# A third head, earlier values and no matmuls of zeros in a single-core attention block

## The chip, the cores and the metric
The kernel runs on one core of one Trainium2 chip. The metric is the device time of one execution in microseconds, the median of several runs. TensorE's clock has two levels in this trace, 2.4 GHz (granted clock 1.00) and 1.2 GHz (0.50).

## The reference, cut to what matters
```
x: (32, 256, 32, 32) f32                       # 32 images, 256 channels, 1024 tokens
h   = group_norm(x, 8 groups) * norm_w + norm_b
qkv = einsum(h, qkv_w) + qkv_b                 # 1x1 convolution to q, k, v
attn = softmax(q k^T / 16)                     # 1024 x 1024 per image, over keys
h   = attn v
out = x + einsum(h, proj_w) + proj_b
```

## The kernel before, in words
Weights are folded first. The key and query weights make one matrix M, so scores are (M n) times n, where n is the normalised image; the value and projection weights make one matrix W2, so the projection needs no pass of its own. M and W2 are scaled by a power chosen from their largest entry: `spread_largest` puts each partition's largest value on a diagonal, one matmul (`largest_everywhere`) spreads it over all partitions, `scale_from` makes the factor. Every product of floats is done as three f16 products (`split_product`, L711): high by high, high by low, low by high. So each tensor (n, t = M n, v = W2 n, the probabilities p) exists as a high part, made by ACT, and a low part, made by DVE (POOL for n from the second image on).

One slot g is one tile of 128 queries; there are 32 x 8 = 256 slots. For a slot TensorE makes 12 matmuls of 512 columns (`scores`), one value projection of 6 matmuls of 257 columns for the next slot (`v_piece`; the 257th column is the query term that completes the logit), and in four slots of eight 6 matmuls of 512 columns for t (`t_piece`). DVE takes the row maximum (`maximum`), forms the shift (`top_logit`, `logit_shift`), ACT the exponent with its row sum (`exponent`), DVE the inverse, ACT and DVE p_hi and p_lo. SP issues two DMA transposes per slot. Four slots are one half H. The weighted sum of a half (`values`) is 4 parts of 12 matmuls of 512 columns, one part a slot, and needs the transposes of all four tiles; `result` adds it to x on DVE; SP stores an image when both halves are done.

Everything is in program order on each engine, with semaphores between them. The order is written out by hand: `LAG = 7` starts the values of half H in slot 4H + 7; `T_AT`, `STATS_AT`, `GROUP_AT`, `NORMALISE_AT` and `HIGH_AT` say in which slot of an image the t pieces and the next image's statistics and normalisation stand. `uses` lists, in order, what goes into the two PSUM banks ps_x; each use waits until the one two places back has been read (`evacuated`). Scores alternate between two PSUM tiles ps_s, so scores(g) wait for exponent(g - 2).

The head: M's product (L804 to L813, done at `m_done`), W2's product (L821), M's scale, the first 128 columns of t (`first`), scores(0), W2's scale and parts, v(0, 0), the other 384 columns of t's first half, then the slots. Before and between, `keep_busy` (L697) issues 3, 5, 6 and 8 matmuls of zeros that nothing reads. The statistics of image 0 are DVE's (`channel_stats`, L435), W2 stays in PSUM until it has been scaled.

Of the kernel before, what the change touches and what calls it, by code (L numbers as in the profile page):

```python
# [6 lines left out]
def attention_program(nc, x, small, norm_wb, qkv_w, proj_w_t, out):  # L7
# [5 lines left out]
    P = 128  # L13
# [14 lines left out]
    SLOTS = B * QT  # L28
    HALVES = 2 * B
# [3 lines left out]
    LAG = 7  # L33
    END = 4 * (HALVES - 1) + LAG + 5

    T_AT = {1: (0, 0, 1), 2: (0, 1, 1), 5: (1, 0, 0), 6: (1, 1, 0)}
    STATS_AT = {0: 0, 1: 1}
    GROUP_AT = 1  # L40
    NORMALISE_AT = 2
    HIGH_AT = {2: 0, 3: 1}
    LOAD_AT = 1

# [6 lines left out]
    pieces, uses = {}, []  # L51
# [6 lines left out]
    will_make("first")  # L58
    will_make("v", 0, 0)
    for m in range(CK):  # L60
        will_make("t", 0, m, 0, bank=False)
    for g in range(SLOTS):
        b, i = divmod(g, QT)
        if i in T_AT and b + T_AT[i][0] < B:
            will_make("t", b + T_AT[i][0], T_AT[i][1], T_AT[i][2], bank=(b > 0))
        if g + 1 < SLOTS:
            will_make("v", *divmod(g + 1, QT))
# [3 lines left out]
    with ctx:  # L71
# [31 lines left out]
        bv = sb("bv", [P, CK], f32)  # L103
        m_hi = sb("m_hi", [P, CK, C], f16)
        m_lo = sb("m_lo", [P, CK, C], f16)
        w2_hi = sb("w2_hi", [P, CK, VW], f16)
        w2_lo = sb("w2_lo", [P, CK, VW], f16)
        rowmax = sb("rowmax", [P, 2, CK], f32)
# [51 lines left out]
        zeros_ready = sem("zeros_ready")  # L160
# [9 lines left out]
        w2_done = sem("w2_done")  # L170
        bout_done = sem("bout_done")
# [14 lines left out]
        gstep = sem("gstep")  # L186
        wide_ready = sem("wide_ready")
# [39 lines left out]
        def t_place(b, m, h):  # L227

            if (b, h) == (0, 0):
                return slice(P, HALF), ps_o[m][:, 0:HALF - P]  # L230
            if b == 0 or (b, h) == (1, 0):
                return slice(h * HALF, (h + 1) * HALF), ps_o[m][:, :]
            return slice(h * HALF, (h + 1) * HALF), bank_of("t", b, m, h)[:, :]

        SPANS = (slice(0, P), slice(P, HALF), slice(HALF, N))
# [5 lines left out]

        def part_at(g):

            H, k = divmod(g - LAG, 4)
            return (H, k // 2, k % 2) if g >= LAG and H < HALVES else None

        def result_at(g):

            H, k = divmod(g - LAG - 2, 4)
            return (H, k // 2) if g >= LAG + 2 and k % 2 == 0 and H < HALVES else None  # L250

        @block.sync
        def _(sp):
# [25 lines left out]

            for g in range(END):  # L280
                b, i = divmod(g, QT)
                if 1 <= g <= SLOTS:
                    transpose(g - 1)
                if i == LOAD_AT and b + XRING - 2 < B:
                    load(b + XRING - 2)
                for of in ((g,) if g < SLOTS - 1 else (g - 1, g) if g == SLOTS else ()):
                    H, k = divmod(of - LAG - 4, 4)
                    if k == 0 and 0 <= H < HALVES - 1 and H % 2 == 1:
                        sp.wait_ge(res_ready, CK * (H + 1))
                        sp.dma_start(out_v[H // 2], ximg[:, (H // 2) % XRING, :, :]).then_inc(stored[(H // 2) % XRING], 16)  # L290
# [10 lines left out]
        def _(pool):  # L301
# [27 lines left out]

            for b in range(1, B):  # L330
# [3 lines left out]
                if b == 1:  # L334
                    add_bias(0)
# [3 lines left out]
        def _(act):  # L339
# [5 lines left out]
            def split_high0(s):  # L345

                act.wait_ge(nbias_ready, 1)
                for c in range(CK):
                    last = nc.scalar.activation(n_hi[:, 0, c, SPANS[s]], ximg[:, 0, c, SPANS[s]], ACT.Identity,
                                                bias=nbias[:, c:c + 1], scale=rstd[:, c:c + 1])  # L350
                last.then_inc(nhi0[s], 1)
# [29 lines left out]
            nc.scalar.activation(nwb[:, :, :].rearrange("p s c -> p (s c)"), ps_x[1][:, 0:2 * C], ACT.Copy).then_inc(nwb_ready, 1)  # L381
            split_high0(0)
            act.wait_ge(factor_ready, 1)
            for k in range(CK):
                nc.scalar.activation(m_hi[:, k, :], m_place(k), ACT.Copy, scale=fcols[:, 0, k:k + 1]).then_inc(mhi_ready, 1)
            split_high0(1)
            act.wait_ge(piece_done, pieces["first",] + 1)
            act.wait_ge(tbias_ready, 1)
            for m in range(CK):
                last = nc.scalar.activation(t_hi[:, 0, m, 0:P], bank_of("first")[:, m * P:(m + 1) * P], ACT.Identity,  # L390
                                            bias=tbias[:, m:m + 1])
            last.then_inc(piece_hi, 1)
            split_high0(2)
            act.wait_ge(factor_ready, 2)
            for k in range(CK):
                nc.scalar.activation(w2_hi[:, k, 0:C], w2_place[:, k, :], ACT.Copy,
                                     scale=fcols[:, 1, k:k + 1]).then_inc(w2hi_ready, 1)

            for g in range(SLOTS + 1):
                b, i = divmod(g, QT)  # L400
                if g < SLOTS:
                    v_high(b, i)
                if g == 0:
                    for m in range(CK):
                        t_high(0, m, 0)
                if g >= 1:
                    probability_high(g - 1)
                if g < SLOTS:
                    exponent(g)
                    if i in T_AT and b + T_AT[i][0] < B:  # L410
                        t_high(b + T_AT[i][0], T_AT[i][1], T_AT[i][2])
                    if i in HIGH_AT and b + 1 < B:
                        split_high(b + 1, HIGH_AT[i])

        @block.vector
        def _(dve):
# [58 lines left out]
            def query_term(b, k):  # L475

                dve.wait_ge(piece_hi, pieces["v", b, k] + 1)
                V.tensor_scalar(dquery[:, k:k + 1], bank_of("v", b, k)[:, C:VW], dconst[:, :], unscale[:, 0:1],  # L478
# [408 lines left out]
```

## Time and profile before

| what | value |
|---|---|
| median of 3 runs | 1703.59 us (1703.25 to 1704.04) |
| the profiled execution's own time | 1703.9 us |
| its span | 1702.2 us |
| TensorE busy | 1686.5 us, 99% |
| DVE busy | 1294.4 us, 76% |
| ACT busy | 856.1 us, 50% |
| granted TensorE clock, mean | 0.996 |

The span is from the first to the last instruction of the program. An engine's busy time is a sum over stages with different limits; where TensorE waits is told by the views of its waits and by the windows. A matmul's shown duration is longer than the distance to the next one's start, since they are pipelined.

### The profile page before, as it was taken

The numbers are of one execution on the slowest core, as the hardware profiler recorded it, in microseconds if no ns is written. First come the engines' busy times: TensorE is split into PE (matmuls) and PEld (weight loads), VectorE is DVE, ScalarE is ACT, GpSimd is POOL, SyncE is SP. The second block draws the span as 40 slices with busy tenths as digits, with TensorE's granted clock in tenths as the row PEclk, the third lists the DMA queues.
The fourth block names the chain that finished last, engine by engine and source line by source line (L and its number), as shares of the span: only waits on it lengthen the run. The fifth ranks groups of instructions, "written<-read, shape, count | busy, mean of one in ns | idle before, by whom it ended". The sixth has DMA issues, their size and how long they took to land.

```text
span 1702.2 us, 23336 instructions
## 1 busy us (share of the span) xinstructions
PE 1686.5 (99%) x8548; PEld 840.8 (49%) x8548; DVE 1294.4 (76%) x2814; ACT 856.1 (50%) x1229; POOL 258.4 (15%) x164
## 2 busy tenths in 40 slices
PE   8899999999999999999999999999999999999999
PEld 4444445544444544544444544454454544444454
DVE  6877777777777787777777777877777777778764
ACT  3555545555455554455554455544555544555542
POOL 0211101111011111011111111110111110111100
PEclk8999999999999999999999999999999999999999
DMA  2656565555665555555566555555655556555555
GB/s 80 116 110 133 126 131 121 121 106 130 128 133 108 108 131 126 129 128 115 105 134 126 135 108 110 126 129 125 135 104 108 137 124 136 106 117 120 105 106 117
DMA packets 559363, 203.94 MB, mean 120 GB/s; under 512 B 541969, under 2 KB 542225, under 8 KB 559250
## 3 DMA queue, kind: packets, MB, share of 16 engines
q1 hardware_dynamic: 559104, 202.45, 56.1%
q8 instruction: 69, 1.13, 0.3%
q14 instruction: 44, 0.36, 0.1%
q10 hardware_dynamic: 146, 0.01, 0.0%
HBM read 34.61 MB, written 33.55 MB: 40 GB/s over the span
## 4 chain that ended last, share of the span: by engine, by line
PE 98%; DVE 1%; ACT 1%; issue 0%; DVEq 0%
PE ps_s L711 38%; PE ps_x L711 19%; PE ps_o L781 13%; PE ps_o L783 13%; PE ps_o L782 13%; PE ps_o L711 0%; DVE negmax L483 0%; ACT prob L365 0%; PE ps_s L804 0%; PE ps_x L697 0%; DVE t_lo L466 0%; PE ps_x L796 0%; PE ps_s L821 0%; ACT t_hi L356 0%; DVE norm L460 0%
## 5 line engine op out<-in xcount | busy, mean ns | idle before, releaser
L373 ACT ACTIVATE p_hi<-prob,inverse 128x1024 f16<-128x1024 f32 x256 | 294.0, 1148 | 401.8 <-DVE inverse L507 401.8
L365 ACT ACTIVATE prob<-ps_s,shift,unscale 128x1024 f32<-128x1024 f32 x256 | 308.2, 1204 | 259.0 <-DVE shift L496 259.0
L711 PE MATMUL ps_s<-n_hi,t_hi 128*128 128x512 f16 x1024 | 389.6, 380 | 5.6 <-DVE t_lo L466 2.5
L483 DVE TENSOR_REDUCE negmax<-ps_s 128x1 f32<-128x1024 f32 x256 | 312.3, 1220 | 108.3 <-PE ps_s L711 108.3
L711 PE MATMUL ps_s<-n_hi,t_lo 128*128 128x512 f16 x1024 | 389.5, 380 | 0.0
L711 PE MATMUL ps_s<-n_lo,t_hi 128*128 128x512 f16 x1024 | 389.4, 380 | 0.0
L781 PE MATMUL ps_o<-pt_hi,v_hi 128*128 128x512 f16 (+1 forms) x1024 | 387.2, 378 | 0.0
L782 PE MATMUL ps_o<-pt_lo,v_hi 128*128 128x512 f16 (+1 forms) x1024 | 387.2, 378 | 0.0
L783 PE MATMUL ps_o<-pt_hi,v_lo 128*128 128x512 f16 (+1 forms) x1024 | 387.2, 378 | 0.0
L512 DVE SCALAR_TENSOR_TENSOR p_lo<-prob,inverse,p_hi 128x1024 f16<-128x1024 f32 x256 | 327.8, 1280 | 1.2 <-ACT p_hi L373 1.2
L311 POOL TENSOR_TENSOR n_lo<-norm,n_hi 128x1024 f16<-128x1024 f32 x62 | 132.0, 2129 | 322.4 <-ACT n_hi L343 322.4
L478 DVE TENSOR_SCALAR dquery<-ps_x,dconst,unscale 128x1 f32<-128x1 f32 x256 | 69.0, 270 | 145.2 <-ACT v_hi L360 144.9
L306 POOL TENSOR_TENSOR rstd<-var,mhalf 128x2 f32<-128x2 f32 x32 | 22.2, 693 | 1032.7 <-DVE var L454 1032.7
L466 DVE SCALAR_TENSOR_TENSOR t_lo<-ps_x,tbias,t_hi 128x512 f16<-128x512 f32 x122 | 91.7, 751 | 91.2 <-ACT t_hi L356 91.2
L711 PEld LDWEIGHTS ps_s<-n_hi,t_lo 128*128 128x128 f16 x1024 | 100.5, 98 | 121.7 <-issue 1.3
L782 PEld LDWEIGHTS ps_o<-pt_lo,v_hi 128*128 128x128 f16 x1024 | 100.2, 98 | 120.1
L781 PEld LDWEIGHTS ps_o<-pt_hi,v_hi 128*128 128x128 f16 x1024 | 100.2, 98 | 120.1
L783 PEld LDWEIGHTS ps_o<-pt_hi,v_lo 128*128 128x128 f16 x1024 | 100.2, 98 | 120.0
L711 PEld LDWEIGHTS ps_s<-n_hi,t_hi 128*128 128x128 f16 x1024 | 100.4, 98 | 101.7 <-issue 3.2
L711 PEld LDWEIGHTS ps_s<-n_lo,t_hi 128*128 128x128 f16 x1024 | 100.5, 98 | 94.1 <-issue 1.0
L711 PE MATMUL ps_x<-w_hi,n_hi 128*128 128x257 f16 x512 | 141.0, 275 | 3.5 <-DVE w_lo L645 3.5
L711 PE MATMUL ps_x<-w_hi,n_lo 128*128 128x257 f16 x512 | 140.5, 274 | 0.0
(112 smaller groups left out, 1717.9 us busy)
## 6 DMA issues: line engine op xcount, KB each, us to landing
ximg<-in_x SPq DMA_DIRECT2D x31, 1024.0 KB, 5.3
out<-ximg SPq DMA_DIRECT2D x31, 1024.0 KB, 4.8
pt_hi<-p_hi SPq DMA_TRANSPOSE x256, 3.0
pt_lo<-p_lo SPq DMA_TRANSPOSE x256, 3.1
ximg<-in_x SPq DMA_DIRECT2D x2, 512.0 KB, 5.5
out<-ximg SPq DMA_DIRECT2D x3, 256.0 KB, 3.6
wqk<-in_qkv_w SPq DMA_DIRECT2D x1, 512.0 KB, 4.3
wv<-in_qkv_w SPq DMA_DIRECT2D x1, 256.0 KB, 6.0
```

What stands on the lines that cost most here:

```text
L306: G.tensor_tensor(rstd[:, :], var[:, :], mhalf[:, :], ALU.pow).then_inc(rstd_ready, 1)
L311: G.tensor_tensor(n_lo[:, b % 2, :, at], norm32[:, :, at], n_hi[:, b % 2, :, at], ALU.subtract).then_inc(nlo_ready, 1)
L365: nc.scalar.activation(prob[:, j, :], ps_s[g % 2][:, :], ACT.Exp, bias=shift[:, j:j + 1], scale=unscale[:, 0:1], accum_out=rowsum[:, j:j + ...
L373: nc.scalar.activation(p_hi[:, j, :], prob[:, j, :], ACT.Copy, scale=inverse[:, j:j + 1]).then_inc(phi_ready, 1)
L466: V.scalar_tensor_tensor(out=t_lo[:, b % 2, m, keys], in0=bank, scalar=tbias[:, m:m + 1], in1=t_hi[:, b % 2, m, keys], op0=ALU.add, op1=AL ...
L478: V.tensor_scalar(dquery[:, k:k + 1], bank_of("v", b, k)[:, C:VW], dconst[:, :], unscale[:, 0:1], ALU.add, ALU.mult).then_inc(dq_ready, 1)
L483: V.tensor_reduce(negmax[:, g % GT:g % GT + 1], ps_s[g % 2][:, :], AX.X, ALU.max, negate=True).then_inc(max_ready, 1)
L512: V.scalar_tensor_tensor(out=p_lo[:, j, :], in0=prob[:, j, :], scalar=inverse[:, j:j + 1], in1=p_hi[:, j, :], op0=ALU.mult, op1=ALU.subtra ...
L711: last = T.matmul(dst, lhs(k), rhs(k), start=(n == 1), stop=(n == 3 * chunks))
L781: T.matmul(dst, vh, pt_hi[:, r, k, columns], start=(k == 0), stop=False)
L782: T.matmul(dst, vh, pt_lo[:, r, k, columns], start=False, stop=False)
L783: last = T.matmul(dst, vl, pt_hi[:, r, k, columns], start=False, stop=(k == QT - 1))
```

## The change
- All `keep_busy` calls and the memory fill for them go.
- `FIRST = 2 * P`: the first piece of t has 256 columns for two query tiles, one PSUM bank and one semaphore step for each of its two column blocks; the rest of the first half has 256.
- Channel 0's statistics of image 0 are made on ACT (`chunk_stats`: sum, then sum of squared differences), channel 1's stay on DVE.
- ACT normalises spans 0 and 1 ahead of m_hi. W2 is copied from PSUM to SBUF (`w32`) by ACT, and its row maxima and parts are taken from the copy. `scale_from` reads ps_x[1].
- The query terms of tiles 0 and 1 come from 12 one-column matmuls ahead of scores(1); scores(0) and scores(1), their maxima and exponent(0) and (1) stand ahead of W2's parts; then v(0, 0), v(0, 1), v(0, 2).
- In slots 2 to 4 the value projection of the next slot is issued before the t pieces. Image 0's schedule moves: t's second half in slot 2, statistics in slots 3 and 4, normalisation in slot 5, the next image's t in slots 6 and 7.
- Values of half H start in slot 4H + 5 for H < 8, 4H + 6 for H < 16, 4H + 7 beyond; their parts alternate between the two channel blocks, except in the last half. Results and stores follow.
- POOL adds the output bias to image 0 first.

```diff
-    LAG = 7
-    END = 4 * (HALVES - 1) + LAG + 5
-    T_AT = {1: (0, 0, 1), 2: (0, 1, 1), 5: (1, 0, 0), 6: (1, 1, 0)}
+    FIRST = 2 * P
+    START = [4 * H + (5 if H < 8 else 6 if H < 16 else 7) for H in range(HALVES)]
+    END = START[-1] + 5
+    for H in range(HALVES):
+        order = [(0, 0), (1, 0), (0, 1), (1, 1)] if H < HALVES - 1 else [(0, 0), (0, 1), (1, 0), (1, 1)]
+        for k, (c, part) in enumerate(order):
+            PARTS[START[H] + k] = (H, c, part)
+            if part == 1:
+                RESULTS[START[H] + k + 1] = (H, c)
+    def schedule(b):
+        if b == 0:
+            return dict(t={2: [(0, 0, 1), (0, 1, 1)], 6: [(1, 0, 0)], 7: [(1, 1, 0)]}, stats={3: 0, 4: 1}, group=4,
+                        normalise=5, high={5: 0, 6: 1})
...
 ACT
+            def chunk_stats():
+                act.wait_ge(x0_loaded[0], 16)
+                nc.scalar.activation(norm32[:, 0, :], ximg[:, 0, 0, :], ACT.Copy, accum_out=xsum[:, :]).then_inc(astep, 1)
+                act.wait_ge(astep, 1)
+                nc.scalar.activation(nmean[:, :], xsum[:, :], ACT.Copy, scale=-1.0 / N).then_inc(astep, 1)
+                act.wait_ge(chan_clear, 1)
+                nc.scalar.activation(chan[:, 0:1], xsum[:, :], ACT.Copy, scale=1.0 / N)
+                act.wait_ge(astep, 2)
+                nc.scalar.activation(norm32[:, 0, :], ximg[:, 0, 0, :], ACT.Square, bias=nmean[:, :],
+                                     accum_out=xsquare[:, :]).then_inc(astep, 1)
...
+            chunk_stats()
             split_high0(0)
+            split_high0(1)
             act.wait_ge(factor_ready, 1)
...
+            act.wait_ge(w2_done, 1)
+            nc.scalar.activation(w32[:, :, :], w2_place, ACT.Copy).then_inc(w32_ready, 1)
+            exponent(0)
+            for m in range(CK):
+                t_high(0, m, 0)
+            probability_high(0)
+            exponent(1)
             act.wait_ge(factor_ready, 2)
             for k in range(CK):
-                nc.scalar.activation(w2_hi[:, k, 0:C], w2_place[:, k, :], ACT.Copy,
+                nc.scalar.activation(w2_hi[:, k, 0:C], w32[:, k, :], ACT.Copy,
...
 DVE
             maximum(0)
+            for k in range(FIRST // P):
+                query_term(0, k)
+            top_logit(0)
+            logit_shift(0)
+            maximum(1)
+            top_logit(1)
+            logit_shift(1)
             scale_from(1)
...
+            for m in range(CK):
+                t_low(0, m, 0)
+            invert(0)
+            scale_inverse(0)
             for k in range(CK):
                 dve.wait_ge(w2hi_ready, k + 1)
...
 TensorE
-            pe.wait_ge(zeros_ready, 1)
-            keep_busy(3)
-            keep_busy(5)
-            keep_busy(6)
             largest_everywhere(0)
-            keep_busy(8)
...
+            scores(0)
+            pe.wait_ge(dcol_ready, 1)
+            for k in range(FIRST // P):
+                at = slice(k * P, (k + 1) * P)
+                last = split_product(bank_of("query_terms")[:, k:k + 1],
+                                     lambda c: n_hi[:, 0, c, at], lambda c: n_lo[:, 0, c, at],
+                                     lambda c: w2_hi[:, c, C:VW], lambda c: w2_lo[:, c, C:VW], CK)
+            last.then_inc(terms_done, 1)
+            pe.wait_ge(w32_ready, 1)
+            scores(1)
+            largest_everywhere(1)
+            for m in range(CK):
+                t_piece(0, m, 0)
+            for k in range(FIRST // P + 1):
+                v_piece(0, k)
```

## Rows read from the trace of the kernel before

**Rows 1.** The page: engines (busy us, share), two groups, the chain, a DMA's landing.
```profile
PE 1686.5 (99%) x8548; PEld 840.8 (49%) x8548; DVE 1294.4 (76%) x2814; ACT 856.1 (50%) x1229; POOL 258.4 (15%) x164
...
PE 98%; DVE 1%; ACT 1%; issue 0%; DVEq 0%
...
L466 DVE SCALAR_TENSOR_TENSOR t_lo<-ps_x,tbias,t_hi 128x512 f16<-128x512 f32 x122 | 91.7, 751 | 91.2 <-ACT t_hi L356 91.2
...
ximg<-in_x SPq DMA_DIRECT2D x2, 512.0 KB, 5.5
```

**Rows 2.** Waits of TensorE, whole span: us in total, times, longest.
```profile
PE ps_x L711 <- DVE w_lo L645: 3.5, 1, 3.5
PE ps_s L711 <- DVE t_lo L466: 2.5, 2, 2.2
```

**Rows 3.** Windows: stretch, its length, each engine's busy us (instructions), granted clock, DMA.
```profile
28.00:29.00 1.00, 0.00 (x0) 0.00 (x0) 0.75 (x2) 0.58 (x2) 0.00 (x0) 0.67 0.00 0
30.00:31.00 1.00, 1.00 (x6) 0.63 (x5) 0.00 (x0) 0.24 (x1) 0.00 (x0) 0.50 0.06 16
35.00:36.00 1.00, 0.69 (x5) 0.36 (x4) 0.79 (x2) 1.00 (x2) 0.00 (x0) 0.92 0.00 0
52.00:53.00 1.00, 1.00 (x4) 0.39 (x3) 0.68 (x1) 0.29 (x1) 0.00 (x0) 0.62 0.27 51
55.00:56.00 1.00, 1.00 (x6) 0.47 (x5) 1.00 (x1) 1.00 (x1) 0.97 (x1) 0.68 0.00 0
80.00:90.00 10.00, 10.00 (x52) 4.84 (x51) 8.89 (x18) 4.86 (x8) 0.00 (x0) 1.00 0.78 107
```

**Rows 4.** Timeline of TensorE, 7 to 19 us: start, duration, engine, line, operation.
```profile
7.31 3.76 PE L804 MATMUL ps_s<-wks,wqk 128*128 128x257 f32 x8 [0.23 <-DVE wks L547]
...
12.32 1.97 PE L821 MATMUL ps_s<-wpt,wv 128*128 128x256 f32 x8
...
15.43 0.38 PE L790 MATMUL ps_o<-spread,ones 128*128 128x128 f32 x2
...
18.69 0.22 PE L711 MATMUL ps_x<-n_hi,m_hi 128*128 128x128 f16 x1 [1.15 <-DVE m_lo L616]
```

**Rows 5.** Timeline of ACT and DVE, 14 to 19 us.
```profile
14.14 0.88 ACT L349 ACTIVATE n_hi<-ximg,nbias,rstd 128x128 f16<-128x128 f32 x2 [8.67 <-DVE nbias L603]
...
16.83 0.84 ACT L385 ACTIVATE m_hi<-ps_s,fcols 128x256 f16<-128x256 f32 x2 [1.81 <-DVE fcols L584]
...
17.55 1.29 ACT L349 ACTIVATE n_hi<-ximg,nbias,rstd 128x384 f16<-128x384 f32 x2
17.67 0.87 DVE L616 SCALAR_TENSOR_TENSOR m_lo<-ps_s,fcols,m_hi 128x256 f16<-128x256 f32 x2
```

**Rows 6.** Timeline, 27 to 36 us.
```profile
27.74 0.84 ACT L396 ACTIVATE w_hi<-ps_s,fcols 128x256 f16<-128x256 f32 x2 [6.16 <-DVE fcols L584]
...
29.27 0.38 PE L711 MATMUL ps_x<-w_hi,n_hi 128*128 128x257 f16 x1 [3.46 <-DVE w_lo L645]
...
35.08 1.20 ACT L365 ACTIVATE prob<-ps_s,shift,unscale 128x1024 f32<-128x1024 f32 x1
```

**Rows 7.** Timeline of DVE, 36 to 49 us.
```profile
36.63 1.28 DVE L435 BATCH_NORM_STATS2 stats<-ximg 128x6 f32<-128x512 f32 x2
...
46.04 0.27 DVE L478 TENSOR_SCALAR dquery<-ps_x,dconst,unscale 128x1 f32<-128x1 f32 x1
...
46.82 1.22 DVE L483 TENSOR_REDUCE negmax<-ps_s 128x1 f32<-128x1024 f32 x1
...
48.46 1.28 DVE L512 SCALAR_TENSOR_TENSOR p_lo<-prob,inverse,p_hi 128x1024 f16<-128x1024 f32 x1
```

**Rows 8.** Tile pt_lo: from a transpose's issue to its landing, all 256.
```profile
DMA to landing us min/median/max: 3.0/3.1/5.2
```

**Rows 9.** Timeline of TensorE behind its last wait: two matmuls of scores(6).
```profile
63.78 0.38 PE L711 MATMUL ps_s<-n_hi,t_hi 128*128 128x512 f16 x1
64.00 0.38 PE L711 MATMUL ps_s<-n_lo,t_hi 128*128 128x512 f16 x1
```

## The prediction of the change

> **What bounds the kernel now.** First the page's engine table and chain: the tensor engine is busy 99% of the span and 98% of the chain lies on it [rows 1]. So the time is the tensor engine's work plus what it loses by idling or by running at half clock. Then its waits, to see where it idles: the longest are 3.5 and 2.2 us [rows 2], and every one lies before 63.8 us; in the stretch from 80 to 90 us it is full at full clock [rows 3], and the same holds to the last 20 us. Third the clock column: 0.50 stands in 30 to 35 us, and part of the stretches around 28 and 53 us is at it, so a second loss is work at 1.2 GHz [rows 3]. Last the timeline of the first 64 us, to learn which chain feeds those waits.
>
> I express the loss as time passed minus matmul work done at full clock. Steady starts are 0.216 us apart for 512 columns [rows 9] and 0.110 us for 257 columns. When scores(6) starts at 63.78 us [rows 9], done are 72 score matmuls (15.53), 7 value projections of 6 (4.63), the first tile (0.66), its remainder (1.94) and 18 t matmuls (3.88): 26.64 us. Loss: 63.78 - 26.64 = 37.14 us. Behind that point nothing waits, and the last slots keep their plan (the last half starts at slot 259 in both kernels), so the change is decided by this one number. Total matmul work is the same in both: the first tile grows from 128 to 256 columns and its remainder shrinks by as much. The zeros are no useful work, so removing them saves only what queued behind them.
>
> **The head, up to the first scores.** The zeros did not lift the clock for the matrix product: 8 matmuls of 257 columns took 3.76 us, against 1.97 us for 8 of 256 a little later, so the first ran at half rate in spite of the eight zeros before it [rows 4]. I therefore leave its time alone; it ends the chain that DVE's row maxima wait for, at 12.5 us. Moving channel 0's statistics to ACT takes about 1.1 us from DVE there: ACT can start when the image half has landed (1.3 + 5.1 = 6.4 us; median of both halves in [rows 1]), and two 1024-element passes at 1.2 + 0.2 us [rows 6] and three tiny ones end near 10.1, against 11.19 before. It is hidden behind the product: priced at nothing. The row maxima start at 12.5 and the group statistics take 1.3, so ACT may be 1.1 us later than 10.1 at no cost, and each microsecond beyond costs one.
>
> The largest-value matmul stood behind six zeros and started at 15.43 [rows 4]. Now it follows the value-weight product directly (12.32 + 1.97 = 14.3), with its input ready on DVE at 14.03. So the scale is ready about 1.1 us earlier, 15.7 instead of 16.8 [rows 5]. But ACT now has four 256-wide normalisations ahead of m_hi: a pair took 0.88 at 128 and 1.29 at 384 [rows 5], so 1.09 at 256 (estimate between them); 14.14 + 2.15 = 16.25. m_hi 0.84, m_lo half a microsecond behind: first-tile matmuls at 17.7 instead of 18.69. That is 1.0 gained.
>
> Now the clock. TensorE idles from 14.7 to 17.7 where 14 zeros stood (busy 1.46 + 1.89 us). What such a gap does was seen before the change: 3.5 us of idle behind the first scores [rows 2, 6] left the engine at 0.50 from about 28.3 until 35.2 [rows 3]. So the first tile's 12 matmuls of 256 columns take 1.3 us (full clock) to 2.6 us (half). I take full for one column block and half for the other, 1.9 us. Evacuating by block: t_hi near 20.3, t_lo 20.8, the second low half of the normalised image (now behind it on DVE) 21.45. Scores(0) start at 21.5; before 20.95. Half 0 at half clock takes 2.6 us. Half 1 needs DVE's low part of 512 tokens (1.03 + 1.25 us behind 21.4, so 23.8): 24.05. With 0.9 us more at half clock it ends at 25.9. So the gain of 1.0 is gone and 0.3 lost.
>
> The query terms are 12 one-column matmuls with a weight load each. No row shows their form; the nearest, 4 float matmuls per 0.58 us, gives 1.7 for 12, and the first tile's start distance of 0.055 gives 0.66. I take 0.7, since the type is the same. Scores(1) 26.5 to 29.25; DVE has the maximum(0) at 26.0 to 27.15, the shift at 28.2, ACT the exponent at 28.25 instead of 35.08 [rows 6]. That is the real gain of the change: softmax runs ahead while W2 is made.
>
> **The price: value weights come late.** DVE: maximum(1) 29.3 to 30.5, shift 31.0, scale 31.9, two t_low 32.85, inverse 33.15. ACT queues p_hi(0) (1.15) and exponent(1) (1.2) ahead of w2_hi, which starts at 35.4. In the trace w2_hi started at 27.74 and the first projection at 29.27, 1.53 later [rows 6]. So v(0,0) starts at 36.95, 7.7 us later than before, and TensorE idles from 30.8 to then: 6.1 us, the longest hole of all. Behind it the clock is low; rows show 3.4 us (52.2 to 55.7) and 6 us (29.3 to 35.2) of work at half rate behind idling [rows 3]. I take 3.4: v00 and v01 take 1.3 each and v02 1.1, scores(2) 40.6 to 43.2. Before, scores(2) were at 40.45: about level. With the longer one it is 1.3 us later.
>
> **The fill.** From here DVE sets the pace. One slot from maximum to p_lo is 48.46 - 46.82 = 1.64 [rows 7], p_lo 1.26 to the next start, query term, low values and inverse 46.82 - 46.04 = 0.78, one channel's statistics 1.48 [rows 7]. From maximum(2) at 43.4: slot 2 = 1.64 + 0.88 (bias fold, 35.75 to 36.63) + 1.26 + 0.52 + 1.35 (two t_low at 0.75 [rows 1], overlapping by 0.07 each) = 5.65; slot 3 = 0.26 + 1.64 + 1.26 + 0.52 + 1.48 = 5.15; slot 4 to the end of p_lo(3) = 0.26 + 1.64 + 0.1 + 1.28 = 3.3. That is 57.5. A transpose lands 3.1 us later [rows 8]: 60.6. The first values (half 0, now slot 5) wait for it, while scores(5) end at 56.4. So TensorE idles 4.2 us once more, and starts the values at half clock: 8 matmuls at 0.427 instead of 0.216, 1.7 lost.
>
> **The sum.** At 60.6 done are 72 score matmuls (15.53), 6 projections (3.97), 12 of 256 columns twice (2.59), 12 t matmuls (2.59): 24.68. Loss 35.9 + 1.7 = 37.6, against 37.14: +0.5 us. The span becomes 1702.7. The profiled execution took 1703.9 with a span of 1702.2, and the median is 1703.59, 0.3 below it; so the median becomes **1704.1 us**. Moved DMAs: the store of an image goes two slots earlier in the first halves, behind transposes nobody waits for in a hurry; priced at nothing, with 1.1 us a half as the bound below.
>
> **Steady part.** Values five slots behind need the transposes of tile 4H+3 just in time. From the end of scores(4H+4) to the values TensorE has 2.6 + 0.66 + 2.6 + 1.3 = 7.15 us of other work; DVE needs 0.1 + 1.64 + 1.28 and the transpose 3.1, 6.15. Slack 1.0, so no wait. The two empty value slots (37 and 70) move work and remove none. On POOL the bias of image 0 now stands ahead of image 1's deviation: it starts when the bias is ready near 56.3 and takes half of the 6.5 us that four such passes took before, so it is done by 59.6, before image 1's variance (60.4): nothing; if the bias came a microsecond later it would still be hidden. Queued behind the new wait for the float copy of W2 on TensorE are scores(1), but ACT makes that copy by 21.7, five microseconds early.
>
> **A rule of the Trainium skill against the change.** The trace shows 0.50 behind each of the idle stretches named, and none is behind a zero matmul [rows 3]. The Trainium skill, "TensorE: Matmul & The Clock Gate", section "Why this matters for your kernels", advises against idle gaps between bursts of matmuls, since the clock falls to its lower level behind them. By that rule all three holes above end at 1.2 GHz, the first one included: the first tile then takes 2.6 us, some 0.6 more than in the sum, 1704.7. The trace agrees with it behind the 3.5 us wait.
>
> **Rivals.**
> A: slower. The clock rises late in the head, because eight zeros no longer precede the products. Place: the small products before 12.5 us and the value-weight product, 1.15 + 0.58 + 1.97 us at full rate. At half rate they add 3.7; less the 0.5 to 0.7 that ACT's order hides, +3.1: 1707.2. It decides once the value-weight product takes over 3 us. For: the zeros were real load. Against: the 3.76 us row, dense by itself, precedes the rise.
> B: slower. Just-in-time values stall. Landing reached 5.2 us at most against 3.1 [rows 8], which overshoots the slack by 1.1; at 3 to 7 of the first eight halves, +3 to +8: 1707 to 1712. Against: loads and stores are issued in slots 1 and 5, away from tiles 3 and 7.
> C: faster. The holes cost less: first tile at full clock (-0.6), W2 chain 1 us shorter, values at full clock (-1.7) and a little shorter fill: loss 33.7, 1700.2 at the best, about 1701.5 as its middle.
> D: Square takes another activation table than Exp. The page has one load of 1.28 us only; two more, one ahead of statistics, move them from 10.1 to 11.4, still hidden: no change. The Trainium skill, "ScalarE: Activation LUTs", section "What ACT_TABLE_LOAD costs", gives 2.66 us a switch; by this estimate they end at 12.8 and the head moves by about 1.6: 1705.7.
>
> **Numbers.** 0.2% (3.4 us) is about what a measurement can tell from no change. Forecast with D 0.72, A 0.10, B 0.10, C 0.08. The range reaches from C's middle to A and B's near end, 1701.3 to 1707.8. Faster by over 0.2% (below 1700.2) only the far end of C and the unseen: 0.07. Slower (above 1707.0): most of A and B and 0.02 of the rest, 0.19. Within: 0.74.
>
> **What would show it.** First projection near 37 us behind 6 us of idle; first value matmul near 60.6, waiting for a transpose, at 0.50; no waits behind 65 us. Wrong, if the value-weight product takes over 3 us (A), if waits stand on values after 90 us (B), or if scores(2) end before 42 or the values start before 58 us (C).

## The result: slower by 0.36%, and the profile after

The changed kernel took 1708.47 us in the median of 6 runs, from 1707.98 to 1711.03; the kernel before took 1703.28 beside it. The ratio is 1.0036, with a 95% interval of 1.0026 to 1.0046. A later job with 5 more runs of the changed kernel gave 1710.67, ratio 1.0046 (1.0032 to 1.0059). The 11 runs together have a median of 1710.36 and fall into two groups: four from 1707.98 to 1708.60 (median 1708.28), all of the first job, and seven from 1710.14 to 1711.03 (median 1710.67), two of the first job and all five of the later one. The forecast was 1704.1 with a range up to 1707.8. The profiled execution is of the lower group: 1708.6 us, span 1706.9, which is 4.7 more than before.

The page of the changed kernel, its engines and chain, as in [rows 1]:

```profile
PE 1681.2 (98%) x8538; PEld 839.7 (49%) x8538; DVE 1290.9 (76%) x2810; ACT 860.5 (50%) x1237; POOL 258.2 (15%) x164
...
PE 91%; DVE 5%; ACT 2%; issue 1%; DMA 1%; DVEq 0%; ACTq 0%
...
L833 PE MATMUL ps_o<-pt_hi,v_hi 128*128 128x512 f16 (+1 forms) x1024 | 388.0, 379 | 6.7 <-DMA pt_lo<-p_lo 6.7
```

TensorE is still busy for nearly the whole span, but 9% of the chain now lies outside it, on other engines and the DMA, against 2% before. TensorE's waits over the whole span, as in [rows 2]:

```profile
PE ps_o L833 <- DMA pt_lo<-p_lo: 6.7, 4, 4.1
PE ps_x L765 <- DVE w_lo L700: 5.9, 1, 5.9
PE ps_o L765 <- DVE m_lo L657: 3.1, 1, 3.1
PE ps_x L846 <- DMA norm_row<-in_norm_wb: 2.6, 1, 2.6
PE ps_s L853 <- DVE wks L591: 2.5, 1, 2.5
PE ps_s L765 <- DVE n_lo L635: 1.8, 1, 1.8
```

The first row holds two things: one wait of 4.1 us, the third hole that the prediction has, and 2.7 us in three further waits. The same view from 100 to 300 us shows these three alone; in the kernel before it has no row of TensorE:

```profile
PE ps_o L833 <- DMA pt_lo<-p_lo: 2.7, 3, 1.4
PE ps_x L765 <- DVE t_lo L507: 0.3, 1, 0.3
```

Between the starts of two matmuls they are 0.81, 0.78 and 1.58 us over the steady distance, 3.2 in sum; they end at 117.1, 169.8 and 223.3 us.

Windows of the changed kernel, columns as in [rows 3]: scores(0), the idle stretch, the first projections, the first values.

```profile
17.00:27.00 10.00, 8.10 (x37) 3.82 (x38) 6.21 (x17) 2.27 (x5) 0.00 (x0) 0.51 0.00 1
28.00:34.00 6.00, 3.50 (x24) 2.15 (x21) 4.27 (x17) 2.53 (x5) 0.00 (x0) 1.00 0.01 3
34.00:41.00 7.00, 3.57 (x17) 2.49 (x18) 2.87 (x5) 3.61 (x7) 0.00 (x0) 0.52 0.38 73
61.00:65.00 4.00, 3.82 (x11) 1.41 (x12) 3.86 (x10) 2.44 (x3) 0.69 (x1) 0.58 0.31 60
```

A hole is a stretch in which TensorE idles; the three are the 3.1, 5.9 and 4.1 us ahead of the first t piece, the first projection and the first values. In this execution all three left work at the lower level of 1.2 GHz. The Trainium skill, "TensorE: Matmul & The Clock Gate", section "Why this matters for your kernels", warns of idle gaps between bursts of matmuls; the trace agrees at each of the three.

The sum in the prediction's own measure, time passed minus matmul work at full clock: scores(6) start at 66.12 us; done by then are 72 score matmuls, 7 projections, both 256-column pieces, 12 t and 12 value matmuls, 27.94 us. Loss 38.18, against 37.14 before: +1.0. Behind that point the three waits add 3.2, a wait for t_lo at 278.9 us adds 0.45, and one at scores(8) 0.17, while the kernel before has one of 0.15 of its own at 115.9 us. Together 4.7 us, the difference of the spans.

### The profile page after: what moved, and what is told of

The parts are those of the page before. It is cut to its first block, busy times and chain, and to the rows that moved or that the text cites. A ratio compares the mean times of both kernels' runs of the same rounds, so it can differ in the third digit from the quotient of the medians.

```text
span 1706.9 us, 23319 instructions
## 1 busy us (share of the span) xinstructions
PE 1681.2 (98%) x8538; PEld 839.7 (49%) x8538; DVE 1290.9 (76%) x2810; ACT 860.5 (50%) x1237; POOL 258.2 (15%) x164
## 4 chain that ended last, share of the span: by engine, by line
PE 91%; DVE 5%; ACT 2%; issue 1%; DMA 1%; DVEq 0%; ACTq 0%
PE ps_s L765 36%; PE ps_x L765 18%; PE ps_o L833 12%; PE ps_o L835 12%; PE ps_o L834 12%; DVE negmax L528 1%; DMA pt_lo<-p_lo 1%; ACT prob L398 1%; DVE t_lo L507 1%; DVE p_lo L557 0%; DVE ntop L535 0%; DVE norm L501 0%; DVE v_lo L513 0%; ACT t_hi L389 0%; DMA cols<-in_small 0%
## 5 line engine op out<-in xcount | busy, mean ns | idle before, releaser
L765 PE MATMUL ps_x<-w_hi,n_hi 128*128 128x257 f16 (+1 forms) x516 | 141.9, 275 | 5.9 <-DVE w_lo L700 5.9
L765 PE MATMUL ps_x<-w_hi,n_lo 128*128 128x257 f16 (+1 forms) x516 | 141.2, 274 | 0.0
```

Of the source, the lines that this page charges most:

```text
L765: last = T.matmul(dst, lhs(k), rhs(k), start=(n == 1), stop=(n == 3 * chunks))
```

## The experiments

Times below are medians; the kernel before stood between 1703.28 and 1703.36 in every job. Where a run is compared with the change, it is with the 1710.36 of all its 11 runs, or with its two groups, 1708.28 and 1710.67. As seven of those 11 are of the upper group, a kernel with most runs in its lower group looks up to 2 us better against 1710.36 than it is; group against group is the safer comparison.

**The old head without its zeros (e1).**

```diff
-            V.memset(n_lo[:, 1, 0, 0:HALF], 0.0).then_inc(zeros_ready, 1)
-            keep_busy(3)
-            keep_busy(5)
-            keep_busy(6)
-            keep_busy(8)
```

> The kernel before with its 22 matmuls of zeros removed and nothing else. Theory (the new head's loss is clock and just-in-time values together): the old head leans on zeros from 13.9 to 17.5 us to keep the clock, so the first t piece and scores(0) fall to 1.2 GHz: +1.5 to +3.5 us on the kernel before, 1705 to 1707. Rival (zeros never mattered, the whole 5 us is the new order): within 0.5 us of the kernel before.

Measured 1704.21 (1700.79 to 1706.15), ratio 1.0005 (0.9996 to 1.0014). In its profile the first t piece starts at 18.00 us instead of 18.69, as nothing is queued ahead of it, and scores(0) at 20.80 instead of 20.95. On the other side scores(0) ran at half rate from their first matmul, where with the zeros they did so from about their fourth. So the two sides nearly cancel in the old order: under the theory's range, and a little over the rival's. The times hold together less without the zeros: all but seven of the 33 runs of before beside it lie from 1703.1 to 1704.1 (four of the seven near 1700.6), those without zeros spread over 5.4 us.

**Later values, halves 1 to 7 (e2).**

```diff
-    START = [4 * H + (5 if H < 8 else 6 if H < 16 else 7) for H in range(HALVES)]
+    START = [4 * H + (5 if H < 1 else 6 if H < 16 else 7) for H in range(HALVES)]
```

> The changed kernel with values of half 0 still in slot 5, but of halves 1 to 7 one slot later (4H + 6). Theory (three just-in-time waits on pt_lo at 116, 169 and 222 us cost 0.8 + 0.8 + 1.6 us): these waits vanish and nothing else moves: 3.0 to 3.6 us below the changed kernel, about 1705. Rival (the waits only shift work that TensorE would idle for elsewhere, and what counts is the head and the clock): less than 1 us below the changed kernel.

Measured 1707.14, 3.2 below the change; group against group it is 2.9 and 3.3 (1705.38 and 1707.39). Its waits for pt_lo over the whole span are only the first one:

```profile
PE ps_o L833 <- DMA pt_lo<-p_lo: 4.1, 1, 4.1
PE ps_x L765 <- DVE w_lo L700: 5.9, 1, 5.9
```

The theory holds: the three waits vanish, and the time falls by what they cost. The profiles show it apart from the head: from the start of scores(6) to the end of the span it is 1637.6 us here, 1640.8 and 1640.9 in the two of the change.

**Zeros in the three holes, with the change's values (e3) and with the later ones (e4).** The tile of zeros is a part of t_lo that nothing else uses yet, and `keep_busy` is the helper of the kernel before, with the PSUM bank as an argument; neither is shown.

```diff
             largest_everywhere(0)
+            pe.wait_ge(zeros_ready, 1)
+            keep_busy(11, ps_x[0])
...
+            pe.wait_ge(zeros_ready, 1)
+            pe.wait_ge(dq_ready, FIRST // P)
+            keep_busy(22, ps_x[0])
             for k in range(FIRST // P + 1):
                 v_piece(0, k)
...
+                if g == START[0]:
+                    pe.wait_ge(zeros_ready, 1)
+                    evacuated("v", *divmod(g + 1, QT))
+                    keep_busy(15, bank_of("v", *divmod(g + 1, QT)))
                 if g in PARTS:
                     values(*PARTS[g])
```

> The changed kernel with matmuls of zeros put into its three holes (11 ahead of the first t piece, 22 ahead of the first value projection, 15 ahead of the first values), none of which should delay the work behind them. Theory (half clock costs the head about 1.1 in scores(0)'s end, 1.2 in the projections, 1.5 in the values, and DVE passes on what is earlier): 3 to 5 us below the changed kernel, 1703.5 to 1705.5, granted clock 1.00 from 12 to 1700 us. Rival (the chain through DVE and ACT hides half-rate matmuls): less than 1.5 us below.

> Both edits of the two kernels before this one. Theory (two independent losses): the sum of both gains, 6 to 8.5 us below the changed kernel, 1700 to 1702.5, and so faster than the kernel before by 1 to 3 us. Rival (they overlap: with a warm clock the values of half 2, 4 and 6 come even more in need of the transposes, or the later values eat the gain): no more than 5 us below the changed kernel.

Measured 1702.89 and 1701.73, so 7.5 and 8.6 below the change's 1710.36. Both kernels have two groups: 1702.3 to 1703.3 (nine of 11 runs) and 1705.9, and 1699.1 to 1700.1 and 1701.5 to 1703.0. Group against group the first is 5.4 and 4.8 us below the change, about the upper end of what was expected, and the second 8.7 and 8.6, just over it; the rest of the 7.5 is that more of its runs were of the lower group. The later values gain 3 to 4 us here too. What makes the groups, the next job asks.

**The change once more, and one hole at a time (e6, e7, e8).**

> The changed kernel once more, unaltered, as the reference of the runs beside it. Theory: where the clock rises in the head differs from execution to execution, so its times fall in two groups some 2.5 us apart (seen: about 1708.2 and 1710 to 1711), median 1707.5 to 1710; if the profiled execution is of the upper group, the value-weight product (8 matmuls, 1.97 us at full clock) takes over 3 us in it and the first projection starts later than 38 us. Rival: one group, and the spread is noise.

Measured 1710.67, all five runs from 1710.36 to 1710.77: the upper group alone. The timeline of TensorE of that profile shows why:

```profile
13.10 3.70 PE L870 MATMUL ps_s<-wpt,wv 128*128 128x256 f32 x8
...
19.72 0.27 PE L765 MATMUL ps_o<-n_hi,m_hi 128*128 128x256 f16 x1 [2.70 <-DVE m_lo L657]
```

and the same two rows of the first profile of the change, of the lower group, beside [rows 4]:

```profile
11.82 1.97 PE L870 MATMUL ps_s<-wpt,wv 128*128 128x256 f32 x8
...
17.13 0.28 PE L765 MATMUL ps_o<-n_hi,m_hi 128*128 128x256 f16 x1 [3.05 <-DVE m_lo L657]
```

Same code, 3.70 against 1.97 us for the value-weight product: in the one execution the clock rose ahead of it, in the other behind it, and the first t piece stands 2.6 us later. (The granted clock reads 1.00 in the rows ahead of the first change that the profile records, at 1.2 GHz too; there only the durations tell the level.) The span is 2.1 us longer, which is the distance of the groups within 0.3 us. So the point of the rise makes the two groups, as far as one profile of each can show it. The Trainium skill, "TensorE: Matmul & The Clock Gate", section "What's actually happening", says that the point varies from run to run of the same kernel, by 0.5 us either way, since the chip's own count does not begin with the program. These two profiles agree that it varies, but by more: in the one it lies ahead of 11.8 us, in the other the product that started at 13.10 ran at half rate nearly to its end at 16.8. Why, they don't show.

The three kernels with zeros in one hole only take one of the three insertions above each.

> The changed kernel with 11 matmuls of zeros only in the first hole, ahead of the first t piece. Theory (scores(0) ran at 1.2 GHz for 5.1 us, and everything behind them starts later): scores(0) at full clock, the first projection about 1.5 to 2 us earlier (35.5 to 36 us), 1.5 to 2.5 us below the changed kernel. Rival (scores(0) are hidden behind DVE's own chain, which ends 1.4 us before them): no more than 0.7 us.

> The changed kernel with 22 matmuls of zeros only in the second hole, ahead of the first value projection. Theory (three projections at half clock, 3.7 us instead of 2.0, stand ahead of scores(2), which set DVE's pace): scores(2) 1.5 to 1.9 us earlier, the first values as much, 1.5 to 2 us below the changed kernel. Rival (DVE has other work until then): below 0.7 us.

> The changed kernel with 15 matmuls of zeros only in the third hole, ahead of the first values. Theory (8 value matmuls at half clock, with nothing else limiting): 1.4 to 1.7 us below the changed kernel, first values still at about 61 us. Rival (scores(6) to (8) would wait for DVE anyway): below 0.5 us.

Measured 1705.89, 1708.31 and 1706.94: 4.5, 2.1 and 3.4 below the change, each blurred by the groups (1705.47 to 1710.08 for the second). The stretches in the profiles tell it without them. For the first hole it is the stretch from the first t piece to the start of scores(1): 9.8 us in the first profile of the change, 6.9 in the first of the three, so 2.9 us, 1.2 of them ahead of scores(0) and 1.7 in scores(0). From the first projection to scores(2) the change took 3.78 and the second 2.45. From the first value matmul to scores(6) the change took 4.94 and the third 3.25. So in that execution the holes cost 2.9, 1.3 and 1.7 us, by work at 1.2 GHz, and each of the three kernels comes out nearer to its theory than to its rival. The prices are not fixed ones, since the clock falls and rises at other points in each execution. The first stretch took 6.9 us in all six profiles with zeros in the first hole (e3, e4, e6, e12 to e14) and 8.2 to 9.8 in the eight of the new head without: 1.2 to 2.9 us. In the later profile of the change the first hole cost 1.6.

In the third kernel the first values wait 0.8 us behind the zeros and run at full clock:

```profile
60.21 0.38 PE L839 MATMUL ps_o<-pt_hi,v_hi 128*128 128x512 f16 x1 [0.82 <-DMA pt_lo<-p_lo]
...
61.00:65.00 4.00, 4.00 (x24) 2.08 (x22) 3.77 (x6) 2.17 (x4) 0.08 (x1) 1.00 0.45 89
```

Zeros that meet the lower level take longer. In the kernel with zeros in the first hole alone the clock rose late (its value-weight product took 3.64) but ahead of the zeros: 11 of them took 2.54 us, and the first t piece waited another 0.32 us for m_lo. In the profile with all three holes filled they took 3.62 us and the first t piece started right behind them, at 20.52 against 19.72 in the later profile of the change. It was made up at once, as the first tile then ran at full clock: scores(0) started at 23.77 against 23.95.

**Zeros at the start only (e9).**

```diff
+            pe.wait_ge(zeros_ready, 1)
+            keep_busy(3, ps_x[0])
             pe.wait_ge(ones_ready, 1)
...
             T.matmul(ps_x[1][:, 0:2 * C], ones[0:1, :], norm_row[:, :], start=True, stop=True).then_inc(norm_spread, 1)
+            keep_busy(5, ps_x[0])
```

> The changed kernel with only the first 3 and the next 5 matmuls of zeros of the kernel before put back, at the very start, ahead of the weight products; the three holes stay empty. Theory (without them the clock rises in half of the executions only after the value-weight product, 3.7 us instead of 1.97, which makes the upper group of times): that product takes 1.97 us in the profile, the upper group is gone, median 1708.0 to 1708.6, 1.5 to 2.5 us below the unaltered change in the last job (1710.67). Rival (the rise is chance whatever runs first): the two groups stay, median 1708.5 to 1710.7.

Measured 1707.66 (1707.08 to 1709.14), 3.0 below the job before and 0.6 below the change's lower group: more than the theory's difference, and a little under its absolute range. Above 1709.2 there is nothing. The value-weight product took 1.97. Over all profiles: with the zeros at the start (the kernel before, this one and the last three below) that product took 1.97 in five of five; without them in the new head it took 1.97 in five (the change, e2, e7, e8, e10) and 3.6 to 3.8 in five (the change again, e3, e4, e6, e11). In the old head without zeros it took 1.97. So the zeros at the start, which looked idle in the trace of before, bring the rise ahead of this product; by the profiles alone five of five could still be luck, and the times of the last three kernels below say the same more strongly. A spread of 2 us is left. One part of it may be the holes, as the price of the first differs by up to 1.7 us; here it was 1.2, since scores(0) happened to run at full clock. The kernel before has a second group too, with its zeros in place: of 100 runs 16 took 1700.4 to 1700.8, about 2.8 below the others.

**All values at seven slots (e10).**

```diff
-    START = [4 * H + (5 if H < 8 else 6 if H < 16 else 7) for H in range(HALVES)]
+    START = [4 * H + 7 for H in range(HALVES)]
```

> The changed kernel with all values seven slots behind, as in the kernel before. Theory (the first early values only fill a hole that DVE's chain makes, so all work ahead of tile 3's transposes is the same): the hole of 4.2 us before slot 5's values goes, but slots 5 and 6 wait for exponent(3) and (4) instead; the just-in-time waits of 3.2 us go too. In sum 2 to 4 us below the change. Rival (early values gain what they were made for): the idle time in slots 3 to 6 is larger by more than 3.2 us, and the time is that of the change or above.

Measured 1709.4, 1.1 above the lower group of the change, and its profile is one with the early rise (1.97). The theory fell, the rival holds. The three waits are gone, but a larger one came, and its reason is neither exponent:

```profile
PE ps_x L765 <- POOL n_lo L330: 8.3, 1, 8.3
PE ps_x L765 <- DVE w_lo L700: 5.9, 1, 5.9
```

Without values in slot 5 TensorE comes to image 1's first t piece before image 1 is normalised. That chain (DVE, ACT, POOL) is the next one behind tile 3's transposes, and only the early values of half 0 lie ahead of it. That they start in slot 5 is worth having: the kernel with slot 5 for half 0 alone took 1707.14. That the seven halves after it start five slots behind is not.

**ACT's order (e11).**

```diff
-                    normalise=2, high={2: 0, 3: 1})
+                    normalise=2, high={2: 0, 4: 1})
```

> The changed kernel with the second high part of the next image one slot later on ACT (slot 4 instead of 3, images 1 on). Theory (the waits at 117 and 170 us come from that pass standing ahead of the value projection's high part, which DVE waits for 1.4 us before its maximum): DVE's maximum in slot 12 starts 1.0 us earlier and the waits of 0.8 us at 117 and 170 are gone, that of 1.6 at 223 is below 0.8; 2 us less waiting in the profile. Rival (the result pass on DVE or the transposes' landing make them): the three waits stay within 0.3 us.

Measured 1707.49, 2.9 below the change, with the clock late in its profile. The theory holds in part: the wait at 170 is gone and that at 223 is 0.2 us, but the first one, now at 119 us, stayed, and from 100 to 300 us it is the only one reported on pt_lo:

```profile
PE ps_o L833 <- DMA pt_lo<-p_lo: 0.7, 1, 0.7
```

In the change DVE reads, around the wait at 117 us:

```profile
106.87 1.28 DVE L557 SCALAR_TENSOR_TENSOR p_lo<-prob,inverse,p_hi 128x1024 f16<-128x1024 f32 x1
109.53 0.28 DVE L524 TENSOR_SCALAR dquery<-ps_x,dconst,unscale 128x1 f32<-128x1 f32 x1 [1.39 <-ACT v_hi L393]
...
110.13 0.73 DVE L566 SCALAR_TENSOR_TENSOR ximg<-ps_o,unscale,ximg 128x512 f32<-128x512 f32 x1
...
110.84 1.22 DVE L528 TENSOR_REDUCE negmax<-ps_s 128x1 f32<-128x1024 f32 x1
...
112.47 1.29 DVE L557 SCALAR_TENSOR_TENSOR p_lo<-prob,inverse,p_hi 128x1024 f16<-128x1024 f32 x1
```

and in this kernel, one slot like it:

```profile
110.53 0.28 DVE L524 TENSOR_SCALAR dquery<-ps_x,dconst,unscale 128x1 f32<-128x1 f32 x1 [0.44 <-ACT v_hi L393]
...
111.84 1.21 DVE L528 TENSOR_REDUCE negmax<-ps_s 128x1 f32<-128x1024 f32 x1
```

The scores of the tile ended at 109.1 and at 111.1 us. So DVE's maximum came 1.7 us behind them in the change and 0.8 here. In the change DVE idled 1.39 us for the projection's high part, because ACT had image b + 1's second high part (1.04 us) ahead of it, and then did a result pass of 0.73 us before the maximum. That is what ate the slack. In this kernel's profile the transpose behind the wait at 119 landed 4.1 us behind p_lo's end instead of 3.1, so the microsecond won on DVE was lost again there; what made the landing late is not shown. In e14 below, with the same order on ACT, it took 3.1 and there was no wait.

**All of it taken back (e12).**

> The later values (half 0 in slot 5, halves 1 to 7 at 4H + 6), zeros in the three holes (11, 22, 15) and the 3 and 5 at the start. Theory (all losses named so far taken back): no upper group, 1699.0 to 1699.8, faster than the kernel before by 0.2%. Rival (zeros at the start do not settle the rise): groups at 1699.5 and 1702.5 as without them, median 1701 to 1702.

Measured 1698.98, 1698.29 to 1699.53, one group, ratio 0.9976 (0.9966 to 0.9987), as the theory had it and at the lower edge of its range: faster than the kernel before by 0.24%, and than the change by 11.4 us (9.3 against its lower group). Even its slowest run is below the kernel before's fastest of 1700.39. It differs from the kernel of 1701.73 above by the zeros at the start alone, and the upper group of that one is gone. The granted clock reads 1.00 over its whole profile; the matrix product at 7.31 us still took 3.29 us, so part of it ran at half rate, and the level was the upper one from the value-weight product on. Its larger waits are:

```profile
PE ps_s L771 <- DVE n_lo L637: 2.4, 2, 1.8
PE ps_x L754 <- DVE t_lo L583: 1.4, 1, 1.4
PE ps_x L771 <- DVE w_lo L702: 1.2, 1, 1.2
PE ps_o L839 <- DMA pt_lo<-p_lo: 0.8, 1, 0.8
```

A wait row alone doesn't show the holes here, since zeros fill them; the next experiment asks what bounds the third.

**Two further edits to it (e13, e14).** Image 1's statistics one slot later; and, in the second, also the change's own value slots and the later second high part on ACT.

```diff
-            return dict(t={2: [(0, 0, 1), (0, 1, 1)], 6: [(1, 0, 0)], 7: [(1, 1, 0)]}, stats={3: 0, 4: 1}, group=4,
+            return dict(t={2: [(0, 0, 1), (0, 1, 1)], 6: [(1, 0, 0)], 7: [(1, 1, 0)]}, stats={4: 0, 5: 1}, group=5,
```

> The fastest version so far (later values, zeros at the start and in the three holes) with image 1's statistics one slot later, so that none stands ahead of p_lo(3) on DVE. Theory (the hole ahead of the first values, 4.2 us in the change, is the end of DVE's chain, of which 1.5 us are the statistics of one channel): the first values start 1.3 to 1.5 us earlier, zeros and wait there shrink to about 2.8 us, 1.0 to 1.5 us below 1698.98, if image 1's normalised halves still come in time for its first t piece. Rival (what is taken out ahead of the values comes back as a wait for POOL's low half ahead of t(1, 0, 0)): within 0.4 us.

> The change's own value slots (4H + 5), with all zeros, the later statistics, and the second high part one slot later on ACT. Theory (the just-in-time waits have two causes: ACT's order at 117 and 170, and a collision of transposes with a DMA at 223): no more than 1 us of waits on pt_lo after 100 us, so 0.3 to 1 us above the kernel beside this one. Rival (values five slots behind need more slack than any order gives): 2 us or more above it.

Measured 1700.16 and 1699.92. In the first, scores(0) to the first values is 35.35 us instead of 36.35, so DVE's chain does bound the third hole, though by 1.0 us and not 1.3 to 1.5. But the rival decides the time, and more than that, it is 1.2 us above the kernel it was made from, which was run in another job:

```profile
PE ps_x L771 <- POOL n_lo L331: 1.8, 1, 1.8
```

What is taken from the one chain comes back in the other: the first values come 1.0 us earlier behind scores(0), and from scores(6) to the end it is 1639.6 us instead of 1637.6. The second has no wait on pt_lo reported after 100 us (one gap of 0.2 us is left, at 215) and is 0.2 us below the first, within its noise: with ACT's order changed and the clock settled, values five slots behind cost nothing, and gain nothing either. That is a little better than its theory, and its rival fell. Both kernels ran in one group of times, 1699.4 to 1701.1 and 1699.6 to 1700.6, so with the zeros at the start 30 runs of three kernels have no upper group.

## Why the prediction was wrong

**Steady part: "Slack 1.0, so no wait". This step failed**, and with 3.2 us it is the largest part of the miss in the profiled execution. The prediction counted, on DVE, from the end of the scores straight to the maximum (0.1 us). Measured were 1.7 us: 109.1 to 110.84, which turns a slack of 1.0 into a lack of 0.6; the 0.24 us from a landing to the first matmul, which the sum lacked as well, makes it 0.8. What it left out is DVE's order in that slot: query term, low values, inverse and a result pass stand ahead of the maximum, and the first of them waits for ACT. With zeros in the holes alone (e3) the three waits stayed at 0.8, 0.8 and 1.5 us; in e14, with the pass on ACT moved as well, two are gone and the third is 0.2, and e11, with that pass moved alone, loses one and most of another. That shows the order at work. Values in an even half (the first of an image) needed 0.8 us more than there was, and at 223 us 1.6, as the transpose there landed 3.8 us behind p_lo instead of 3.1, in both profiles of the change. In the odd halves the transposes landed 0.8 to 0.95 us ahead of their use, near the slack computed. The wait of 0.45 us for t_lo at 278.9 us was not in the sum either.

**Rival B came true by place and price, not by its mechanism.** It had waits on just-in-time values at three to seven halves, at 1.1 us each; there were three at 0.8 to 1.6. Its cause, landings at up to 5.2 us, made only a part of the third. It was given 0.10. Without the three waits both groups of the change would stand inside the range, near 1705.1 and 1707.5, so this step alone carries the miss.

**Rival A came true in part of the executions.** The argument against it, "dense by itself, precedes the rise", took one execution of the kernel before as the rule. Without zeros at the start the clock rose late in five of ten profiles of the new head. Its price was put at 3.1 us; the spans differ by 2.1. In the 11 runs of the change seven are of that group. The prediction's sentence that the zeros did not lift the clock for the matrix product is right for the one trace it read and hid what they do for the product behind it. With zeros at the start the matrix product took 3.76 us there but 2.96 to 3.47 in the four other profiles; without them it took 3.60 to 3.77 in all eleven. So the price of the removed zeros was a chance, and the sum had none of it.

**The head and the fill.** In the profiled execution the step values held well: the first t piece at 17.13 (17.7 forecast), scores(0) at 21.53 (21.5), first projection at 37.43 (36.95) behind 5.9 us of wait (6.1), first values at 61.18 (60.6), 4.1 us of wait (4.2), 8 of the value matmuls at half rate. The head ran 0.6 us ahead of the forecast up to the first t piece; the first tile lost as much, 4.4 us from there to scores(0) instead of 3.8. That scores(0) started on time is two errors that cancel, and so luck. Behind that start one term was too small and one too large. Scores(0) ran at half rate for all their 12 matmuls, to 26.6 instead of 25.9, where the prediction ended the low level after 3.4 us. The query terms were the reverse, 0.37 us for 12 instead of 0.7, which gave half of it back. Together the loss rose by 1.0 instead of 0.5. That all of scores(0) ran at half rate was the chance of this execution; in the later profile the clock rose after seven of their matmuls.

**The rule weighed against the change**, that idle gaps bring the lower level, was given 0.6 us for the first tile beyond the sum. The first tile ran at the lower level from its second matmul on, and so did scores(0) behind it. The 0.6 us came as the rule had it, and were not seen in the time because the head was as much early. By the single holes the low level costs 2.9 + 1.3 + 1.7 us in this profile. The sum contained 0.6 (3.8 us from the first tile to scores(0) against 3.2 at full clock) + 1.0 (4.4 us from scores(0) to their end against 3.4) + 1.2 + 1.7 of these.

**Rival C** fell: the first tile and the first values ran at half clock, and the values started at 61.18 and 63.11 us in the two profiles, not before 58. **Rival D** fell: one table load of 1.28 us stands in the profile after, so Square needed no other table, and the price of a switch that the Trainium skill gives in "ScalarE: Activation LUTs", section "What ACT_TABLE_LOAD costs", was not paid. The statistics on ACT ended at 9.3 us (10.1 forecast), hidden.

**The range** ended at 1707.8 because A and B were taken as alternatives with 0.10 each; both acted, B in both profiles and A in seven of 11 runs by their times.

What stays open: how much of the spread of 2 us that is left with zeros at the start alone is the first hole, since that kernel has one profile; what sets the kernel before's own second group; and why the transposes landed late at 223 us in the change and at 119 in one other kernel. Not tested is the kernel before with its own holes filled with zeros. It too has work at 1.2 GHz behind them [rows 3], so how much of the 0.24% gained in the end is the new order and how much the zeros is not shown.

## What to carry to other kernels

When a just-in-time slack is worked out, follow the engine's own order in that very slot and every wait in it, ACT's queue included; a chain of bare durations is a lower bound. Matmuls of zeros that seem to do nothing in one execution may decide whether the clock has risen by a given product: compare several executions, and look at the duration of one fixed product, before they are priced at zero. A hole that cannot be filled with useful work was worth filling here with zeros that end near the arrival of the awaited data, as the work behind it then starts at full clock. And when times fall into groups, compare group with group: a median moves with the share of the groups.

## What the runs showed of the hardware

The clock's rise in the head isn't fixed by the code: the same kernel ran its 8 matmuls of 256 columns in 1.97 or 3.70 us, and its times fell into groups some 2.4 us apart (spans of the two profiles 2.1). Ahead of the first recorded change of the clock the profile reads 1.00 also where matmuls run at half rate (13.10 to 16.8 us in the later profile of the change). Twelve one-column matmuls with weight loads start 0.03 us apart, half of the 0.055 that the 128-column ones had at full clock in the kernel before; it is 0.03 at 1.2 GHz (the change, 26.6 to 27.0 us) and at 2.4 GHz (the kernel of 1698.98).
